# Self-attention's output projection moved to the head of the grouped-attention block, with residual, norms and halves tile by tile

### Which function is being tuned?

```python
def _layernorm(x, axis=-1, eps=1e-05):
    m = jnp.mean(x, axis=axis, keepdims=True)
    v = jnp.var(x, axis=axis, keepdims=True)
    return (x - m) / jnp.sqrt(v + eps)

# _L0_attn_ref: the end of self-attention
out = out.transpose(0, 2, 1, 3).reshape(B, S, E)
return out @ Wo.T + bo

# _L0_ffn_ref: the start of grouped attention
def _rms(x, w):
    return x * jax.lax.rsqrt(jnp.mean(x * x, -1, keepdims=True) + EPS) * w
h = _rms(x, ln_w)
q = (h @ wq).reshape(B, S, NHEADS, HEAD_DIM)
k = (h @ wk).reshape(B, S, KVHEADS, HEAD_DIM)
v = (h @ wv).reshape(B, S, KVHEADS, HEAD_DIM)

x = x + _L0_attn_ref(_layernorm(x, axis=-1), ...)
x = x + _L0_ffn_ref(_layernorm(x, axis=-1), ...)
```

### What does the change do?

The sixteen projection matmuls go from the end of the self-attention block to the start of TensorE's stream in the grouped-attention block, into banks 4 to 7, with no wait for a bank to be read. VectorE does the residual of a tile together with its statistics; the roots on GpSimd are taken a tile at a time; layer norm, second norm, scaling and halves follow a written order of tiles, and TensorE puts the transposes of the next tiles between the value products. The load of ga_wo waits for the four residuals.

```diff
...
     xnT_in_psum, hT_ready, proj_in_psum = sem("sa_xnT_in_psum"), sem("sa_hT_ready"), sem("sa_proj_in_psum")
     qv_ready, k_ready, scores_done, biased_done = sem("sa_qv_ready"), sem("sa_k_ready"), sem("sa_scores_done"), sem("sa_biased_done")
     max_done, exp_done, probs_ready, pT_in_psum = sem("sa_max_done"), sem("sa_exp_done"), sem("sa_probs_ready"), sem("sa_pT_in_psum")
-    pT_ready, av_done, oT_ready, out_in_psum = sem("sa_pT_ready"), sem("sa_av_done"), sem("sa_oT_ready"), sem("sa_out_in_psum")
-    vec_step, pool_step, out_read = sem("sa_vec_step"), sem("sa_pool_step"), sem("sa_out_read")
+    pT_ready, av_done, oT_ready = sem("sa_pT_ready"), sem("sa_av_done"), sem("sa_oT_ready")
+    vec_step, pool_step = sem("sa_vec_step"), sem("sa_pool_step")
     recip_ready, pT_by_act = sem("sa_recip_ready"), sem("sa_pT_by_act")
     slopes = alibi_slopes()
     HC = P // AD
...
                     invert_sums(n - 1)
                 if 0 <= n - 1 < QT:
                     store_values(n - 1)
-            for i in range(QT):
-                dve.wait_ge(out_in_psum, i + 1)
-                dve.tensor_tensor(r.att[:, :], ps[:, i % 2, :], r.bo[:, :], ALU.add).then_inc(out_read, 1)
-                dve.wait_ge(out_read, i + 1)
-                own.mark(dve.tensor_tensor(m.x[:, i, :], m.x[:, i, :], r.att[:, :], ALU.add))
-                own.wait(dve)
         @block.scalar
         def _(act):
...
                     values(n)
                 if n >= 4 and n % 2 == 0:
                     weigh_values(n // 2 - 2)
-            pe.wait_ge(oT_ready, N // 2)
-            for i in range(QT):
-                if i >= 2:
-                    pe.wait_ge(out_read, i - 1)
-                for c in range(EC):
-                    last = pe.matmul(ps[:, i % 2, :], r.oT[:, c, i * P:(i + 1) * P], r.wo[:, c, :], start=c == 0, stop=c == EC - 1)
-                last.then_inc(out_in_psum, 1)
-def gqa_block(nc, d, m, ps, r, loaded, prefetch):
+def gqa_block(nc, d, m, ps, r, s, loaded, prefetch):
     sem = lambda name: nc.alloc_semaphore(name)
     stats_ready, rstd_ready, x1_ready, ss_ready = sem("ga_stats_ready"), sem("ga_rstd_ready"), sem("ga_x1_ready"), sem("ga_ss_ready")
...
     oT_ready, out_in_psum, vec_step, pool_step = sem("ga_oT_ready"), sem("ga_out_in_psum"), sem("ga_vec_step"), sem("ga_pool_step")
     x1_added, negmax_done = sem("ga_x1_added"), sem("ga_negmax_done")
     hhi_ready, hlo_ready = sem("ga_hhi_ready"), sem("ga_hlo_ready")
+    self_out_in_psum, self_out_read = sem("ga_self_out_in_psum"), sem("ga_self_out_read")
     recip_ready, pT_by_act = sem("ga_recip_ready"), sem("ga_pT_by_act")
     NQ = FH * FD // E
...
             for dst, src, done, after in prefetch:
                 if after:
                     sp.wait_ge(scores_done, len(units))
+                else:
+                    sp.wait_ge(self_out_read, QT)
                 sp.dma_start(dst, src).then_inc(done, 16)
         @block.gpsimd
         def _(pool):
             own = Steps(pool_step)
-            pool.wait_ge(stats_ready, QT)
-            inverse_root_pool(pool, m.rstd[:, :], m.mv[:, :, 1], 1.0, LN_EPS, QT, m, own).then_inc(rstd_ready, 1)
-            pool.wait_ge(ss_ready, QT)
-            inverse_root_pool(pool, r.rrms[:, :], r.ss[:, :], 1.0 / E, RMS_EPS, QT, m, own).then_inc(rrms_ready, 1)
+            def layer_rstd(i):
+                pool.wait_ge(stats_ready, i + 1)
+                inverse_root_pool(pool, m.rstd[:, i:i + 1], m.mv[:, i, 1:2], 1.0, LN_EPS, 1, m, own).then_inc(rstd_ready, 1)
+            def rms_root(i):
+                pool.wait_ge(ss_ready, i + 1)
+                inverse_root_pool(pool, r.rrms[:, i:i + 1], r.ss[:, i:i + 1], 1.0 / E, RMS_EPS, 1, m, own).then_inc(rrms_ready, 1)
+            layer_rstd(0)
+            for i in range(1, QT):
+                layer_rstd(i)
+                rms_root(i - 1)
+            rms_root(QT - 1)
             for n, (i, c) in enumerate(ropes):
                 pool.wait_ge(rot_done, n + 1)
                 if n >= 2:
...
         @block.vector
         def _(dve):
             own = Steps(vec_step)
-            norm_stats_vector(dve, m, m.x, own, stats_ready)
-            dve.wait_ge(rstd_ready, 1)
-            for i in range(QT):
+            dve.wait_ge(loaded, 16 * m.n_gqa_loads)
+            def residual(i):
+                dve.wait_ge(self_out_in_psum, i + 1)
+                own.mark(dve.tensor_tensor(s.att[:, :], ps[:, 4 + i, :], s.bo[:, :], ALU.add))
+                own.wait(dve)
+                own.mark(dve.tensor_tensor(m.x[:, i, :], m.x[:, i, :], s.att[:, :], ALU.add))
+                own.wait(dve)
+                dve.bn_stats(m.bn[:, i, :], m.x[:, i, :]).then_inc(self_out_read, 1)
+                dve.wait_ge(self_out_read, i + 1)
+                dve.bn_aggr(m.mv[:, i, :], m.bn[:, i, :]).then_inc(stats_ready, 1)
+            def layer_norm(i):
+                dve.wait_ge(rstd_ready, i + 1)
                 dve.tensor_scalar(m.x1[:, i, :], m.x[:, i, :], m.mv[:, i, 0:1], m.rstd[:, i:i + 1],
                                   ALU.subtract, ALU.mult).then_inc(x1_ready, 1)
-            dve.wait_ge(rrms_ready, 1)
-            for i in range(QT):
+            def rms_norm(i):
+                dve.wait_ge(rrms_ready, i + 1)
                 dve.tensor_scalar(r.xn[:, i, :], m.x1[:, i, :], r.rrms[:, i:i + 1], CTX_SCALE, ALU.mult, ALU.mult).then_inc(xn_ready, 1)
-            dve.wait_ge(loaded, 16 * m.n_gqa_loads)
             def low_half(i):
                 dve.wait_ge(hhi_ready, i + 1)
                 at = slice(i * P, (i + 1) * P)
                 dve.tensor_tensor(r.hT_lo[:, :, at], r.hT[:, :, at], r.hT_hi[:, :, at], ALU.subtract).then_inc(hlo_ready, 1)
-            for i in range(QT):
+            def turned(i):
                 dve.wait_ge(xnT_in_psum, i + 1)
                 dve.tensor_tensor(r.hT[:, :, i * P:(i + 1) * P], ps[:, i, :].rearrange("p (c t) -> p c t", c=EC),
                                   spread(r.ln_w[:, :], 2, P), ALU.mult).then_inc(hT_ready, 1)
-                if i >= 1:
-                    low_half(i - 1)
-            low_half(QT - 1)
+            residual(0)
+            residual(1)
+            layer_norm(0)
+            residual(2)
+            layer_norm(1)
+            rms_norm(0)
+            turned(0)
+            residual(3)
+            low_half(0)
+            rms_norm(1)
+            layer_norm(2)
+            turned(1)
+            low_half(1)
+            rms_norm(2)
+            layer_norm(3)
+            turned(2)
+            low_half(2)
+            rms_norm(3)
+            turned(3)
+            low_half(3)
             for n, (i, c) in enumerate(ropes):
                 t = i % (S // P)
...
         @block.scalar
         def _(act):
-            for i in range(QT):
+            def squares(i):
                 act.wait_ge(x1_ready, i + 1)
                 act.activation(r.xn[:, i, :], m.x1[:, i, :], ACT.Square, accum_out=r.ss[:, i:i + 1]).then_inc(ss_ready, 1)
-            for i in range(QT):
+            def high_half(i):
                 act.wait_ge(hT_ready, i + 1)
                 at = slice(i * P, (i + 1) * P)
                 act.activation(r.hT_hi[:, :, at], r.hT[:, :, at], ACT.Copy).then_inc(hhi_ready, 1)
+            squares(0)
+            squares(1)
+            for i in range(QT):
+                high_half(i)
+                if i + 2 < QT:
+                    squares(i + 2)
             for i in range(QT):
                 act.wait_ge(v_in_psum, i + 1)
                 act.activation(r.v[:, i, :], ps[:, 4 + i, :], ACT.Copy, scale=KV_UNSCALE).then_inc(v_ready, 1)
...
         @block.tensor
         def _(pe):
             for i in range(QT):
+                for c in range(EC):
+                    last = pe.matmul(ps[:, 4 + i, :], s.oT[:, c, i * P:(i + 1) * P], s.wo[:, c, :], start=c == 0, stop=c == EC - 1)
+                last.then_inc(self_out_in_psum, 1)
+            pe.wait_ge(m.gqa_lo_done, WCHUNKS)
+            def turn_tokens(i):
                 pe.wait_ge(xn_ready, i + 1)
                 for c in range(EC):
                     last = pe.transpose(ps[:, i, c * P:(c + 1) * P], r.xn[:, i, c * P:(c + 1) * P], m.ident[:, :])
                 last.then_inc(xnT_in_psum, 1)
-            pe.wait_ge(loaded, 16 * m.n_gqa_loads)
-            pe.wait_ge(m.gqa_lo_done, WCHUNKS)
             def three_products(bank, i, k):
                 for c in range(EC):
...
                     last = pe.matmul(ps[:, bank, :], x_lo, w_hi, start=False, stop=c == EC - 1)
                 return last
-            for i in range(QT):
+            turn_tokens(0)
+            for i in range(QT):
+                if i + 1 < QT and i >= 1:
+                    turn_tokens(i + 1)
                 pe.wait_ge(hlo_ready, i + 1)
                 three_products(4 + i, i, 0).then_inc(v_in_psum, 1)
+                if i == 0:
+                    turn_tokens(1)
             def project(n):
                 i, c = ropes[n]
...
```

(2 more changed lines are left out.)

### Where does the old version spend its time?

How to read it: one execution, slowest core, us unless ns; L and a number is a source line. 1 busy time by engine, 2 the same in 40 slices (tenths; PEclk the granted TensorE clock), 3 DMA queues, 4 the chain that set the end, 5 groups by cost and what they waited for, 6 DMA issues and landing times. The chain is left out here.

```text
span 1576.1 us, 37389 instructions
## 1 busy us (share of the span) xinstructions
PE 1459.3 (93%) x15218; PEld 875.7 (56%) x15218; DVE 985.3 (63%) x1791; ACT 1078.0 (68%) x1639; POOL 661.1 (42%) x342
## 2 busy tenths in 40 slices
PE   4899999999999999999996986998889699999997
PEld 2455555555555555455543453556654588888885
DVE  5655556555555555655555574448840699888885
ACT  3688888888888888888884352226740478877785
POOL 1455555555545555555540141244530212135653
PEclk9999999999999999999998978998999699999999
DMA  3111111111511111111104002000010589989996
GB/s 133 49 47 42 49 41 49 42 48 42 180 43 43 47 42 48 42 49 41 48 1 169 1 1 95 13 1 1 1 54 0 194 306 336 352 305 346 329 346 163
DMA packets 36313, 163.12 MB, mean 104 GB/s; under 512 B 4528, under 2 KB 5040, under 8 KB 26416
## 3 DMA queue, kind: packets, MB, share of 16 engines
q1 hardware_dynamic: 27360, 105.43, 19.2%
q0 software_dynamic: 8784, 55.32, 10.8%
HBM read 151.30 MB, written 9.44 MB: 102 GB/s over the span
## 5 line engine op out<-in xcount | busy, mean ns | idle before, releaser
L360 POOL TENSOR_TENSOR krstd<-kvar,neg_half 128x16 f32<-128x16 f32 x128 | 417.7, 3263 | 393.8 <-DVE kvar L375 393.8
L339 ACT ACTIVATE probs<-ps 128x1024 f32<-128x1024 f32 x512 | 495.6, 1024 | 124.4 <-PE ps L468 124.4
L483 PE MATMUL ps<-probs,v 128*17 128x256 f32 x4096 | 245.7, 380 | 0.0
L442 PE MATMUL ps<-w_hi,ctx_hi 128*128 128x512 f16 x512 | 195.3, 381 | 5.3 <-DVE ctx_lo L366 2.8
L444 PE MATMUL ps<-w_hi,ctx_lo 128*128 128x512 f16 x512 | 194.0, 379 | 0.0
L443 PE MATMUL ps<-w_lo,ctx_hi 128*128 128x512 f16 x512 | 194.0, 379 | 0.0
L1420 PE MATMUL ps<-mo_blockT,mo_w_hi 128*128 128x128 f16 x992 | 167.7, 219 | 1.1 <-ACT mo_blockT L1186 1.1
L1422 PE MATMUL ps<-mo_blockT,mo_w_lo 128*128 128x128 f16 x992 | 167.7, 219 | 0.0
L1421 PE MATMUL ps<-mo_blockT,mo_w_hi 128*128 128x128 f16 x992 | 167.7, 219 | 0.0
L483 PEld LDWEIGHTS ps<-probs,v 128*17 128x17 f32 x4096 | 107.4, 97 | 103.3 <-DVE v L386 25.1
L468 PE MATMUL ps<-q,kT 64*128 64x256 f16 x2048 | 157.3, 272 | 4.9 <-ACT probs L339 4.7
(11 more groups left out here) (245 smaller groups left out, 2720.6 us busy)
## 6 DMA issues: line engine op xcount, KB each, us to landing
ctx_raw<-in_ctx SPq DMA_DIRECT2D x128, 256.0 KB, 2.7
mo_w_raw<-in_experts SPq DMA_DIRECT2D x16, 2048.0 KB, 9.5
mo_w_raw<-in_experts SPq DMA_DIRECT2D x16, 1024.0 KB, 9.6
ga_w_raw<-in_ffn_wvkq SPq DMA_DIRECT2D x6, 1024.0 KB, 10.4
ga_wo<-in_ffn_wo SPq DMA_DIRECT2D x1, 4096.0 KB, 12.2
wkv_raw<-in_xattn_wkv SPq DMA_DIRECT2D x1, 2048.0 KB, 11.5
out<-x SPq DMA_DIRECT2D x5, 256.0 KB, 6.8
x<-in_x SPq DMA_DIRECT2D x1, 1024.0 KB, 5.0
```

What stands on the lines that cost most here:

```text
L339: act.activation(r.probs[:, (n % 2) * GROUPS + g, :], score_ps[g % 2].rearrange("p a b -> p (a b)"), ACT.Exp, scale=XD ** -0.5).then_inc(e ...
L360: pool.tensor_tensor(r.krstd[:, :], r.kvar[:, :], m.neg_half[:, 0:SH], ALU.pow).then_inc(krstd_done, 1)
L442: pe.matmul(kv_ps, x_hi, r.w_hi[:, at], start=c == 0, stop=False)
L483: last = pe.matmul(acc[g // 2][32 * k:32 * k + VW, (g % 2) * S:(g % 2 + 1) * S], r.v[:, n % VRING, g * GH + k, :], r.probs[:, (n % 2) * GR ...
```

### What were the times without the change?

| what | us |
|---|---|
| median of 3 runs | 1587.2 |
| the runs | 1579.92, 1587.2, 1587.72 |
| profiled execution, its own time | 1578.09 |
| span of the profile | 1576.1 |
| TensorE busy | 1459.3 (93%) |
| VectorE busy | 985.3 (63%) |
| ScalarE busy | 1078.0 (68%) |

### What did the forecast say?

Where the change acts, TensorE was taken to wait on a serial chain of residual, statistics, roots and norms. Values were to end near 994.5 instead of 999.4, so 1587.2 - 5 = 1582 us, range 1574 to 1590.

### What happened to the run time?

Change in run time: -0.4%.

The changed kernel takes 1577.45 us in the median of 20 runs (1567.87 to 1588.07), the kernel before 1583.66 us beside it (20 runs, 1577.14 to 1592.21). The ratio is 0.996, with a 95% interval of 0.9941 to 0.9979; on 1583.66 us that is a gain of 6.3 us, between 3.3 and 9.3. The profiled execution took 1577.13 us, with a span of 1574.7 us, only 1.4 us less than the 1576.1 of before. So the first thing to find out is where 6 us can come from when one trace shows 1.4.

A forecast was written before the change was run, and what follows sets the result against it.

The forecast's parts named there:

- The block boundary ahead of the projection: New boundary before the output-projection matmuls, put at 0.6 us from VectorE's idle time behind today's boundary; projection then ends near 973.4.
- Product 0: Tile 0's value product on TensorE, forecast to start at 978.3 after tile 0's low half, 10 us earlier than before.
- TensorE's wait for tile 0's low half: Before the first value product: transposes to 974.5, then scaling, residual 3 and low half on VectorE to 978.3; 3.8 us.
- that for tile 2's second norm: After turning tile 1, TensorE waits some 2.7 us for tile 1's halves and tile 2's second norm on VectorE (984.9).
- the size of the value phase: From product 0's start at 978.3 to the values' end near 994.5, nearly continuous after the 2.7 us wait; 16.2 us.
- Each tile's transposes: TensorE's transposes of one tile around the value products, put at 0.9 us a tile for four tiles.
- The way to slower: Repeated idle times keep all four value products at the lower clock, 5.1 us each; kernel 1592 us; slower given 0.07.
- That later stages keep the gain: Stages behind the value products follow TensorE in order and keep the 5 us gain to the kernel's end.

### Why was the prediction right in its mechanism and somewhat small in its sum?

The forecast was 1582 us with a gain of 5 us; measured were 1577.45 us and a ratio of 0.996 (0.9941 to 0.9979), a gain of 6.3 us, between 3.3 and 9.3. It lies in the range (1574 to 1590) and on the side given the most chance, within 0.5%. The times alone do not tell 5 from 6.3 us. The forecast time stands 4.6 us above the measured one mostly because it was counted from 1587.2 us, the median of three runs of the kernel before; twenty runs gave 1583.66.

The main cause: while TensorE is still in the 14 us of the projection, tiles 0 to 2 pass through residual and statistics, tiles 0 and 1 through the first norm and tile 0 through the second, so that TensorE's idle time of 11.91 us between the projection and the first transposes becomes two of 3.63 and 2.57 us. From the last store of self-attention's heads to the start of the copy of the last value product out of PSUM the kernel before needed 40.6 and 41.8 us in two traces, the changed one 33.7 us where TensorE had its full clock and 39.0 us where parts ran at 1.2 GHz; the means differ by 4.9 us. That this mean meets the forecast of 5 is in part luck, as the two traces of the changed kernel lie 5.3 us apart. From the end of the projection on the same stretch took 26.6 and 27.0 us before and 22.2 and 19.1 us after. The stage behind, to the first scores of grouped attention, took 63.3 to 63.6 us in all of them.

At the full clock the first value product starts 10.6 us earlier behind the last store, and the four products, with transposes and waits between them, take 14.9 instead of 11.2 us; that leaves the 6.9 us between 40.6 and 33.7. Some 2 of these 6.9 us are clock and not overlap, an estimate from the rows: before, the transposes of four tiles took 3.5 us and the first three matmuls 1.3 us at a granted clock of 0.50; here they took some 2.2 and 0.66 us.

Neither half of the change does it by itself: with the projection moved and the old order kept the ratio was 1.0002 (0.9977 to 1.0028), with the new order and the projection left in its place 1.0007 (0.9977 to 1.0036). These intervals touch that of the whole change (0.9941 to 0.9979) only at its edge, and the traced stretches, 42.5 and 40.7 us, lie with those of the kernel before. A small gain of either half, up to 3.6 us, is not excluded by the times.

Point by point (product 0 is tile 0's product with the value weight, twelve float16 matmuls, product 1 that of tile 1, and the value phase runs from product 0's start to the end of the fourth):

- The block boundary ahead of the projection, the point where all engines meet, was put at 0.6 us. TensorE's idle time there rose from 0.49 to 1.09 us: right.
- Product 0 was to start 19.4 us behind the last store (978.3), 10 us earlier than before. It started after 18.8 us in the trace at the full clock (10.6 us earlier) and after 20.9 us in the other: right.
- TensorE's wait for tile 0's low half was put at 3.8 us and that for tile 2's second norm at 2.7 us. They were 3.63 and 2.57 us: right, with their cause as forecast, tile 3's residual on VectorE ahead of tile 0's low half, and tile 1's low half and tile 2's norm ahead of its transposes.
- The step that failed is the size of the value phase: 16.2 us forecast, 14.9 us measured at the full clock (977.71 to 992.59). Each tile's transposes were taken at 0.9 us from 3.68 us for sixteen, rows that ran behind 11.91 us of idle time at a granted clock of 0.50. At the full clock a tile's transposes took 0.60 to 0.66 us, and the next product started 0.4 to 0.5 us behind their start (983.48 to 983.98). A duration was carried over from a stretch with another clock; with three tiles' transposes inside the phase that is about 1 us of the 1.3. Another 0.3 us is a slip in the sum: product 0 was let run for 2.9 us (978.3 to 981.2), where a product had been put at 2.6 us.
- The way to slower was that shorter, repeated idle times hold TensorE at the low clock through all four products. It happened in part: in one trace product 0 took 4.1 and product 1 4.2 us instead of 2.6 and 2.7, together 3.0 us. The projection lost another 2.1 us in that trace, but that is not this step: the granted clock was 0.50 already in self-attention's last matmuls ahead of it. With both, 1.6 us of gain were left in that execution, and no loss.
- That later stages keep the gain held as far as traces show: from the first scores of grouped attention to the end 513.3 and 513.9 us before, 513.3 and 512.8 after.

Two executions of the changed kernel, with the same instructions and the same two waits, ran products 0 and 1 in 4.1 and 4.2 us, partly at 1.2 GHz, and in 2.6 and 2.7 us, wholly at 2.4 GHz. The Trainium skill's page "TensorE: Matmul & The Clock Gate" says in "Part 1: The HAM clock gate" that how many matmuls run at the low clock at a kernel's start varies from run to run of one kernel. These traces show the like in the middle of a kernel.

What stays open is what decides that clock. Filling both waits with 12 and 8 extra matmuls gave a trace with all products at the full clock, but a ratio of 0.9954 (0.9927 to 0.9981) that can't be told from 0.996; and the second trace of the changed kernel kept the full clock with both waits unfilled. The projection took 13.97 to 14.00 us in the three traces in which self-attention's last matmuls ahead of it ran at a granted clock of 1.00. Where they ran at 0.50, it took 14.75 and 14.78 us in two traces without the boundary ahead of it, and 16.02 to 16.10 us in three traces with the boundary. That the boundary costs the difference is not shown by a run of its own. The second traces of both kernels come from one chip, one of them with the low clock ahead of the projection and one without, so the chip alone does not decide it.

### What carries over to other kernels?

A chain that waits for all tiles of one step is shortened by giving the first tiles something to hide under, here the matmuls ahead of it; the order by tiles without such cover traded one long wait for several short ones here, at a ratio of 1.0007. Where the gain is a few microseconds, compare the same stretch in two traces of each kernel: the whole time hides it, and a single trace can hold a clock that the next one doesn't. Take durations from rows whose granted clock will also hold in the new place.

### What did the runs show of the hardware?

- The same kernel, traced twice, ran one stretch in 39.0 and 33.7 us, with the same order of work, waits equal to 0.01 us, and granted clocks of 0.50 and 1.00 in parts of it. The low clock at the head of the projection was there in the matmuls ahead of it: sixteen float32 matmuls took 13.97 to 14.00 us behind matmuls at 1.00, and 14.75 to 16.10 us behind matmuls at 0.50.
- Stages far from the change moved by more than the change: from the start to the last store of self-attention's heads 955.7 to 965.2 us, and from the first grouped scores to the end 510.8 to 520.0 us over eight traces. In the end-to-end times that is a spread of 16 us in 35 runs of the kernel before (1576.47 to 1592.39).
- A power on GpSimd cost 1.01 us for four columns, and 0.54 to 0.76 us for one, so eight powers of one column took 4.7 us where two of four took 2.0. It lay off the path here: in neither trace of the changed kernel did a wait of VectorE in this stretch end with GpSimd.
